# Batch 0 of a four-layer kernel: its operand stacks made on TensorE, its chain and expert blocks placed earlier, the weights issued by SyncE

## The chip, the cores and the metric

One core of a Trainium2 chip runs the whole program once. The metric is device microseconds of one execution, from the first instruction to the last. The inputs are in HBM at the start, the output is in HBM at the end. Three executions of the kernel before gave 1116.22, 1116.32 and 1117.97 us.

## The reference

The input x has 8 batches of 512 positions and 128 features. Four layers follow one another, each as `x = x + layernorm(layer(layernorm(x)))`. Batches don't touch each other.

```python
# 1 attention: 16 heads of 8 features, bias -|i-j| * 0.5**h
scores = einsum('bhid,bhjd->bhij', q, k) / sqrt(8) + bias
out = softmax(scores) @ v ; out @ out_w.T + out_b
# 2 linear layer with 8 routed LoRA experts of rank 8
result = x @ base_w.T + base_b + 2 * einsum('bsr,erd,bse->bsd', x @ lora_A, lora_B, softmax(x @ router_w.T + b))
# 3 a linear recurrence over the 512 positions
den = den * td + exp(k) ; num = num * td + exp(k) * v ; out = sigmoid(r) * (num / (den + 1e-8)) @ Wo.T
# 4 mixture of 8 experts (128 -> 512 -> 128), 2 chosen per position, all computed
h = relu(einsum('bsd,edh->bseh', x, W1) + b1) ; y = einsum('bseh,ehd->bsed', h, W2) + b2
(y * mask[..., None]).mean(axis=-2)
```

## The kernel before

The five engines each run one list of instructions in order, written out from one plan (`make_plan`, line 77). A plan entry is a name, a batch and a position; positions are counted in slots. A batch has 16 slots of attention (batch b has slots 16b to 16b+15). Every engine sorts all entries by position and runs the pieces that it has. Nothing is scheduled at run time: an engine whose next piece isn't ready stands, and everything behind it on that engine stands too.

In a slot there are four attention units of each of two kinds. An "up" unit is a bf16 matmul of 128x512 scores into a PSUM bank (line 758, `k_stack,q_stack` in the profile) that VectorE reduces to row maxima (line 975, `biased`). Six slots later a "down" unit makes the transposed scores with the maxima subtracted (line 771, `q_stack,k_stack`), ScalarE takes the exponential (line 607), GpSimd multiplies the diagonal block (line 516), and TensorE weighs the values (line 787, `probs,v_aug`). A query or key is split into three bf16 parts (high, middle, low; `qk_parts`), and the matmul reads them as stacked rows: `q_stack` and `k_stack` hold for each head 48 rows of parts, 12 constant rows of the position bias and 2 rows of maxima. The stacks have two buffers, used by even and odd batches. Before a batch's attention the parts are stored to HBM by 12 DMAs (`store_parts`, line 379) and read back in another arrangement by 18 (`stack`, line 389); all of these are issued by SyncE. A matmul of the first unit waits for the stacks (line 752).

Beside the attention of later batches run, for each batch:
- its preparation (`PREPARE`): load of x, layer norm, projections to q, k and v, from slot -18 to -6.4 relative to its own first slot;
- its chain (`CHAIN`): from slot 23.9 to slot 38.4 some 35 steps, in which TensorE, ScalarE, VectorE and GpSimd follow each other: output projection, three more layer norms, routing, recurrence and gate;
- its 32 expert blocks (`expert_up` line 834, `hidden` line 659, `expert_down` line 844), two a slot, from slot 40 (`MOE_AT`) to 56. A block is a matmul of w1 with the weighted x (`x_share,w`) into the one PSUM bank `BANK_Z`, a relu by ScalarE into `hidden`, and a matmul of w2 with `hidden`. The next block's first matmul waits until ScalarE has read the bank (line 841). Ahead of the first block the gate's shares go to HBM and come back spread over all partitions (`shares`, `x_row`), and GpSimd multiplies x with them (line 527).

So attention runs in slots 0 to 134, and experts in slots 40 to 168; from slot 135 on only the chains of the last batches and experts are left.

The weights are loaded by 38 DMAs that ScalarE issues (`load_weights`, line 549) once the stacks of batch 0 have landed. The expert weights are then changed once, between slots 12.8 and 15.3: eight `fold` steps, each a matmul over w1 (line 719) that ScalarE writes back (line 562), and four small ones.

In the rows below, `ps` is all of PSUM, `w` is w1 or w2, `maxima` and `max_parts` are row maxima, and a float32 matmul shows as two instructions in the trace (`x2` for one of 512 columns).

Of the kernel before, what the change touches and what calls it, by code (L numbers as in the profile page):

```python
# [14 lines left out]
P = 128  # L15
# [13 lines left out]
SLOTS = [(0, 0), (0, 1), (0, 2), (1, 0), (1, 1), (2, 0)]  # L29
# [8 lines left out]
RUNS = [(0, 3, 0), (3, 2, 1), (5, 1, 2)]  # L38
# [34 lines left out]
STACK_DMAS = 2 * (len(SLOTS) + len(RUNS))  # L73
STACKS_AT, STACKS_EVERY = -9.9, 0.25


def make_plan():
# [12 lines left out]
    for k, name in enumerate(("fold_gate", "b1_rows", "bias_out")):  # L90
        add(14.9 + 0.1 * k, name, 0)
    add(15.3, "centre", 0)
    for b in range(BATCH):
        base = SLOTS_OF_BATCH * b
        for at, name in PREPARE + CHAIN:
            add(base + at, name, b)
        for k in range(STACK_DMAS):
            add(base + STACKS_AT + STACKS_EVERY * k, "stack", b, k)
# [6 lines left out]
        for e in range(EXPERTS):  # L105
            add(base + max(MOE_AT - 1.5, MOE_AT + 2 * e - 5.0), "share_row", b, e)
            add(base + MOE_AT + 2 * e - 1.3, "x_share", b, e)
        for n in range(UNITS_E):
            odd, at = n % 2, base + MOE_AT + n // 2
            add(at + (0.5 if odd else 0.0), "expert_up", b, n)  # L110
            add(at + (0.55 if odd else 0.05), "hidden", b, n)
            add(at + (1.3 if odd else 0.85), "expert_down", b, n)
# [21 lines left out]
def units_of(s, e):  # L134
# [5 lines left out]
    return up, down  # L140

# [1051 lines left out]
```

## Time and profile before

| | us |
|---|---|
| median of three runs | 1116.32 |
| the profiled execution | 1116.33 |
| its span | 1114.5 |
| TensorE matmuls busy | 971.3 (87%) |
| VectorE busy | 617.3 (55%) |
| ScalarE busy | 585.5 (53%) |
| GpSimd busy | 471.2 (42%) |
| chain that ended last: TensorE's share | 67% |

The span is the time between the first and the last instruction of the profile; the execution is 1.8 us longer. Busy shares are averages over stages of different kinds. The page's slices show TensorE at 9 tenths or more from the tenth slice (about 280 us) to nearly the end, and at 1 to 7 tenths before.

The profile's windows count instructions. Line 975 has two for each up unit (the reduction and the read of its result), so x24 in a window is 12 units, or 3 slots. The boundaries of the windows below are the starts of slots 0, 3, 16, 24, 32, 40 and 56, read from these units.

### The profile page before, as it was taken

What the parts mean: (1) busy time and instruction counts of PE and PEld (TensorE: products, weight loads), DVE (VectorE), ACT (ScalarE), POOL (GpSimd) and SP (SyncE); (2) the same over time, 40 slices, a digit from 0 to 9 for tenths busy, and PEclk for the clock granted to TensorE, in tenths of its full rate; (3) what the DMA queues carried; (4) which work ended last, traced back from release to release, by engine and by line L of the source; (5) the groups of instructions that cost most, each with busy time, mean ns of one, the idle gap of its engine ahead of it and who ended that gap; (6) DMA issues with size and microseconds to landing.
All of it is one profiled execution on the core that took longest, in us unless ns stands there. A gap on an engine that the chain in (4) does not pass through costs nothing.

```text
span 1114.5 us, 13735 instructions
## 1 busy us (share of the span) xinstructions
PE 971.3 (87%) x4085; PEld 349.4 (31%) x4085; DVE 617.3 (55%) x2063; ACT 585.5 (53%) x1133; POOL 471.2 (42%) x864
## 2 busy tenths in 40 slices
PE   2137777776999999999999999999999999989997
PEld 1011112212333343333333332334233333433332
DVE  2247557576657666766676656756676653324100
ACT  4026565445556656575566556655555556433332
POOL 3014354435454455455455445634543454331110
PEclk9998888768999999999999999999999999999999
DMA  3463022003300240015101420132001100200200
GB/s 76 84 185 68 2 55 41 10 6 84 55 29 16 70 79 29 11 44 107 32 11 44 87 53 11 39 80 55 20 1 40 34 11 14 66 20 0 67 20 10
DMA packets 40921, 49.15 MB, mean 44 GB/s; under 512 B 8333, under 2 KB 28998, under 8 KB 39302
## 3 DMA queue, kind: packets, MB, share of 16 engines
q1 hardware_dynamic: 35708, 43.54, 17.0%
q10 hardware_dynamic: 5138, 4.73, 1.5%
q8 instruction: 33, 0.54, 0.2%
q14 instruction: 42, 0.34, 0.1%
HBM read 39.18 MB, written 8.52 MB: 43 GB/s over the span
## 4 chain that ended last, share of the span: by engine, by line
PE 67%; DVE 13%; issue 5%; DMA 4%; POOL 3%; ACT 3%; SPq 3%; ACTq 2%; POOLq 0%; DVEq 0%
PE ps L694 63%; DVE biased L975 4%; PE ps L705 2%; DMA x_row<-shares 2%; ACTq L553 2%; SPq L386 1%; DVE mixed L1050 1%; DMA k_stack<-qk_parts_dram 1%; PE ps L795 1%; POOL x_share L527 1%; DVE den L1058 1%; DMA shares<-share_t 1%; PE ps L777 1%; DVE x_res L942 1%; POOL probs L516 1%
## 5 line engine op out<-in xcount | busy, mean ns | idle before, releaser
L975 DVE CUSTOM_DVE_ANT_0 biased<-ps,band 128x512 bf16<-128x512 f32 x512 | 330.7, 683 | 241.2 <-PE ps L694 240.0
L516 POOL TENSOR_TENSOR probs<-probs,near 128x128 f32<-128x128 f32 x512 | 242.8, 482 | 338.2 <-ACT probs L607 332.2
L607 ACT ACTIVATE probs<-ps 128x512 f32<-128x512 f32 x512 | 279.0, 597 | 55.8 <-PE ps L694 54.8
L664 ACT ACTIVATE hidden<-ps 128x512 f32<-128x512 f32 x256 | 152.6, 596 | 250.8 <-PE ps L694 250.4
L694 PE MATMUL ps<-hidden,w 128*128 128x512 f32 x512 | 282.1, 633 | 0.0
L694 PE MATMUL ps<-x_share,w 128*128 128x512 f32 x512 | 269.0, 607 | 3.4 <-ACT hidden L664 1.9
L694 PE MATMUL ps<-k_stack,q_stack 60*128 60x512 bf16 x512 | 172.1, 408 | 50.4 <-DMA k_stack<-qk_parts_dram 24.4
L694 PE MATMUL ps<-q_stack,k_stack 62*128 62x512 bf16 x512 | 165.1, 401 | 4.7 <-DMA q_stack<-max_parts 3.2
L694 PE MATMUL ps<-probs,v_aug 128*9 128x512 f32 x1024 | 144.7, 639 | 6.5 <-POOL probs L516 6.5
L694 PEld LDWEIGHTS ps<-hidden,w 128*128 128x128 f32 x512 | 81.3, 188 | 149.8 <-issue 100.5
L527 POOL TENSOR_TENSOR x_share<-x_row,h_t_d 128x512 f32<-128x512 f32 x64 | 81.6, 1276 | 105.1 <-DMA x_row<-shares 56.8
L694 PEld LDWEIGHTS ps<-x_share,w 128*128 128x128 f32 x512 | 87.0, 191 | 95.3 <-issue 66.5
L694 PEld LDWEIGHTS ps<-k_stack,q_stack 60*128 60x128 bf16 x512 | 32.9, 95 | 214.6 <-issue 119.1
L932 DVE BATCH_NORM_STATS2 stats_do<-normed_do 128x6 f32<-128x128 f32 x32 | 6.9, 279 | 69.6 <-ACT normed_do L541 69.6
L985 DVE TENSOR_SCALAR max_parts<-ps 16x128 bf16<-16x128 f32 x32 | 8.8, 274 | 61.3 <-PE ps L777 61.3
L975 DVE DVE_READ_ACCUMULATOR2_ANT maxima<- 128x1 f32 x512 | 41.5, 81 | 0.0
L694 PEld LDWEIGHTS ps<-q_stack,k_stack 62*128 62x128 bf16 x512 | 31.0, 95 | 17.1 <-issue 6.8
L694 PEld LDWEIGHTS ps<-probs,v_aug 128*9 128x9 f32 x1024 | 15.3, 89 | 58.2 <-issue 40.2
L495 POOL TENSOR_TENSOR qk<-qk,qk_parts 128x512 f32<-128x512 f32 x16 | 18.3, 1161 | 31.4 <-ACT qk_parts L578 28.9
L705 PE MATMUL ps<-ident,normed_a 128*128 128x128 f32 x32 | 6.5, 339 | 27.3 <-ACT normed_a L620 27.3
L1071 DVE RECIPROCAL den<-den 128x512 f32<-128x512 f32 x8 | 26.8, 3353 | 0.3
L795 PE MATMUL ps<-ident,heads_t 128*128 128x128 f32 x128 | 20.1, 281 | 5.3 <-ACT heads_t L615 5.3
(211 smaller groups left out, 913.8 us busy)
## 6 DMA issues: line engine op xcount, KB each, us to landing
x_row<-shares SPq DMA_DIRECT2D x64, 256.0 KB, 3.9
qk_parts_dram<-qk_parts SPq DMA_DIRECT2D x96, 64.0 KB
q_stack<-qk_parts_dram SPq DMA_DIRECT2D x96, 64.0 KB
k_stack<-qk_parts_dram SPq DMA_DIRECT2D x16, 192.0 KB
x_in<-in_x SPq DMA_DIRECT2D x8, 256.0 KB, 3.9
k_stack<-qk_parts_dram SPq DMA_DIRECT2D x16, 128.0 KB
w<-in_w ACTq DMA_DIRECT2D x1, 2048.0 KB
q_stack<-max_parts SPq DMA_DIRECT2D x128, 2.0 KB
```

What stands on the lines that cost most here:

```text
L386: sp.dma_start(in_rows[i][half, part].rearrange("d h n -> h d n"), qk_parts[i][HALF * half:HALF * half + HALF, part, :]).then_inc(S["parts ...
L495: pool.tensor_tensor(qk[i][:], qk[i][:], qk_parts[i][:, 0, :], ALU.subtract).then_inc(S["qk_rest1"], 1)
L516: pool.tensor_tensor(block_, block_, near[:, head(g, r), :], ALU.mult).then_inc(S["near_done"], 1)
L527: pool.tensor_tensor(x_share[:, n % 2, :], x_row[:, n % ROW_RING, :], h_t_d[:, b % 2, :], ALU.mult).then_inc(S["x_share_s"], 1)
L553: act.dma_start(dst, src).then_inc(S["loaded"], 16)
L607: act.activation(probs[:, step % 2, r, :], ps[:, BANK_EXP[v % 2], :], ACT.Exp, scale=SLOPES[head(step // NT, r)]).then_inc(S["exp_done"], 1)
L664: act.activation(hidden[:, n % 2, :], ps[:, BANK_Z, :], ACT.Relu).then_inc(S["hidden_s"], 1)
L694: return pe.matmul(out, lhs, rhs, start=start, stop=stop, skip_group_check=True, **kw)
L705: last = pe.transpose(misc[:, i * P:(i + 1) * P], src(i), ident[:])
L795: last = pe.transpose(misc[:, i * P:(i + 1) * P], heads_t[:, i * P:(i + 1) * P], ident[:])
L975: dve.tensor_tensor_reduce(biased[:, u % 2, :], ps[:, BANK_MAX[u % 2], :], band[:, (NT - 1 - i) * P:(NT - 1 - i) * P + SEQ], 1.0, LOWEST, ...
L1071: dve.reciprocal(den[:], den[:]).then_inc(S["winv_s"], 1)
```

## The change

Batch 0 gets its own way to its stacks, and other positions. Five parts:

1. **Stacks by TensorE.** For batch 0 `store_parts` and `stack` are gone. Thirteen copies on VectorE (`select`) write selection matrices of zeros and ones, in tiles that the chain uses later and that GpSimd clears first with seven memsets. For each of the 8 head pairs and for q and k, `build` makes a stack in PSUM by four bf16 matmuls of 512 columns (16 x 4 in all), and ScalarE copies it to `q_stack` or `k_stack` (`built`, 16 copies of 128x512). Builds 0 to 3 stand ahead of slot 0, builds 4 to 15 in slots 0.25 to 2.45.
2. **Weights.** SyncE issues them after its first loads, without a wait for the stacks: 30 DMAs, then the x of batch 1, then w1 in 8 DMAs. w2 comes in 8 DMAs at slots 15.3 to 21.6. ScalarE issues none. The folds stand at slots 3.6 to 7.1, half a slot apart, where they had a quarter, and wait for w1 alone.
3. **Chain of batch 0.** Its steps from slot 23.9 on have half the distance: it ends at slot 31.15 (share_t) in place of 38.4.
4. **Experts of batch 0.** The 32 blocks stand at slots 32.5 to 55.1, 0.73 slots apart, in place of 40 to 55.5, 0.5 apart.
5. **Smaller ones.** Stacks of later batches are read back by 12 DMAs of 128 KB with the parts in another order, not 18; expert blocks after the last attention unit (from block 30 of batch 5 on) use two PSUM banks in turn, not one; the constant rows are loaded into the second buffer only.

```diff
-SLOTS = [(0, 0), (0, 1), (0, 2), (1, 0), (1, 1), (2, 0)]
+SLOTS = [(0, 0), (1, 0), (0, 1), (1, 1), (2, 0), (0, 2)]
+CHAIN_AT, CHAIN_FIRST = 23.9, 0.5
+BLOCKS_FIRST_AT, BLOCKS_FIRST_EVERY = 32.5, 0.73
+BUILD_BANKS = (2, 3, 4, 5)
...
-    add(-6.0, "weights", 0)
-    add(12.8, "tables", 0)
+    add(-28.0, "weights", 0)
+    add(-27.0, "expert_weights", 0, 0)
+    add(-15.2, "select", 0)
+    add(3.3, "tables", 0)
     for e in range(EXPERTS):
-        add(12.9 + 0.25 * e, "fold", 0, e)
...
+        add(3.6 + 0.5 * e, "fold", 0, e)
+    for k in range(EXPERTS):
+        add(15.3 + 0.9 * k, "expert_weights", 0, k + 1)
+    for k in range(BUILDS):
+        add(-11.9 + 0.05 * k if k < 4 else 0.25 + 0.2 * (k - 4), "build", 0, k)
...
+            if (b, name) == (1, "load_x"):
+                at = -27.5 - base
...
+            if b == 0 and at < MOE_AT:
+                at = CHAIN_AT + CHAIN_FIRST * (at - CHAIN_AT)
...
+def bank_of_block(k):
+    late = k // 2 + MOE_AT > STEPS * BATCH + LAG
+    return (BANK_Z, BANK_MAX[0])[k % 2] if late else BANK_Z
+
+def blocks_before(k):
+    return k - 1 if bank_of_block(k) != bank_of_block(k - 1) else k
...
+            def built(b, k):
+                act.wait_ge(S["built"], k + 1)
+                act.activation((q_stack, k_stack)[k % 2][:, b % 2, k // 2, :], ps[:, BUILD_BANKS[k % 4], :], ACT.Copy
+                               ).then_inc(S["built_copied"], 1)
...
+            def build(b, k):
+                c, i = k // 2, k % 2
+                if k == 0:
+                    pe.wait_ge(S["const_rows_s"], 64)
+                    pe.wait_ge(S["picked_s"], 1)
+                if k < 2:
+                    pe.wait_ge(S["qk_hi"], i + 1)
+                    pe.wait_ge(S["qk_mid"], i + 1)
+                    pe.wait_ge(S["qk_lo"], i + 1)
+                if k >= 4:
+                    pe.wait_ge(S["built_copied"], k - 3)
+                out = ps[:, BUILD_BANKS[k % 4], :]
+                mm(out, picked_const[0:(BIAS_ROWS, CONST_ROWS)[i], :], const_rows[i], stop=False)
+                for part in range(3):
+                    last = mm(out, picked[i][part][:, P * c:P * c + P], qk_parts[i][:, part, :], start=False, stop=(part == 2))
+                last.then_inc(S["built"], 1)
...
                 if k >= 1:
-                    pe.wait_ge(S["hidden_s"], k)
+                    pe.wait_ge(S["hidden_s"], blocks_before(k))
```

Three places in the order of instructions. The first is TensorE between two steps of batch 0's chain, from the transpose of the normed x (`normed_b`) over the routing (`w_rm`) to the transpose of `outer`. Before:

```order
L705 MATMUL ps<-ident,normed_b 128x128 x4
L694 MATMUL ps<-k_stack,q_stack 128x512
L694 MATMUL ps<-q_stack,k_stack 128x512
L694 MATMUL ps<-k_stack,q_stack 128x512
L694 MATMUL ps<-q_stack,k_stack 128x512
L694 MATMUL ps<-probs,v_aug 9x512 x4
L694 MATMUL ps<-w_rm,h_t_b 128x16 x4
L694 MATMUL ps<-k_stack,q_stack 128x512
L694 MATMUL ps<-q_stack,k_stack 128x512
L694 MATMUL ps<-k_stack,q_stack 128x512
L694 MATMUL ps<-q_stack,k_stack 128x512
L795 MATMUL ps<-ident,heads_t 128x128 x4
```

After that come two more pairs and the values (`probs,v_aug`) before `outer`. With the change the same stretch is, on TensorE:

```order
L781 MATMUL ps<-ident,normed_b 128x128 x4
L770 MATMUL ps<-k_stack,q_stack 128x512
L770 MATMUL ps<-q_stack,k_stack 128x512
L770 MATMUL ps<-k_stack,q_stack 128x512
L770 MATMUL ps<-q_stack,k_stack 128x512
L770 MATMUL ps<-w_rm,h_t_b 128x16 x4
L770 MATMUL ps<-wv,h_t_a 128x128 x4
L770 MATMUL ps<-k_stack,q_stack 128x512
L770 MATMUL ps<-q_stack,k_stack 128x512
L770 MATMUL ps<-k_stack,q_stack 128x512
L770 MATMUL ps<-q_stack,k_stack 128x512
L770 MATMUL ps<-probs,v_aug 9x512 x4
```

The next row is the transpose of `outer`. Between the transposes of `normed_b` and `outer` stand four up and four down units, where six of each stood, and one set of values, not two.

The second place is TensorE at slot 32, where the change puts the first expert blocks of batch 0 (`x_share,w` and `hidden,w`) among attention units:

```order
L770 MATMUL ps<-x_share,w 128x512
L770 MATMUL ps<-k_stack,q_stack 128x512
L770 MATMUL ps<-q_stack,k_stack 128x512
L770 MATMUL ps<-k_stack,q_stack 128x512
L770 MATMUL ps<-q_stack,k_stack 128x512
L770 MATMUL ps<-probs,v_aug 9x512 x4
L770 MATMUL ps<-k_stack,q_stack 128x512
L770 MATMUL ps<-q_stack,k_stack 128x512
L770 MATMUL ps<-k_stack,q_stack 128x512
L770 MATMUL ps<-q_stack,k_stack 128x512
L770 MATMUL ps<-x_share,w 128x512
```

Before, no expert block stood in slots 32 to 40; each slot there had its units and steps of the chain.

The third place is SyncE's list with the change, at the end of the weights. Ahead of `wko` stand 18 of their DMAs, the first loads and the constant rows of the stacks; `qk_parts_dram` is the store of batch 1's parts:

```order
L416 DMA wko<-in_wko 128x128
L416 DMA w_gate<-in_w_gate 128x8
L416 DMA b<-in_b 128x32
L416 DMA b<-in_b 8x128
L416 DMA wo<-in_wo 16x128 x8
L388 DMA x_in<-in_x 128x4x128
L421 DMA w<-in_w 128x512 x8
L453 DMA qk_parts_dram<-qk_parts 8x8x512
```

Before, the x of batch 1 stood behind the stacks of batch 0 on SyncE, and the weights stood on ScalarE ahead of `normed_a` of batch 1. Now the x of batch 1 stands behind 30 weight DMAs.

## Rows read from the trace of the kernel before

**Rows 1.** Windows of whole slots: us, busy us (instructions) by engine, clock, DMA.
```profile
core 0: us, PE busy (x) PEld busy (x) DVE busy (x) ACT busy (x) POOL busy (x), PEclk, DMA share, GB/s
47.40:74.10 26.70, 8.99 (x20) 2.42 (x20) 8.91 (x32) 4.06 (x9) 2.29 (x5) 1.00 0.61 174
74.10:134.10 60.00, 43.46 (x209) 10.69 (x207) 40.59 (x133) 30.89 (x58) 22.13 (x44) 0.88 0.23 47
134.10:171.80 37.70, 30.27 (x154) 6.87 (x150) 23.82 (x81) 25.10 (x47) 20.16 (x40) 0.79 0.20 45
171.80:224.90 53.10, 37.87 (x194) 14.08 (x192) 33.91 (x123) 25.38 (x49) 23.00 (x50) 0.78 0.13 24
224.90:280.60 55.70, 39.95 (x182) 11.53 (x180) 38.43 (x121) 29.22 (x57) 24.76 (x47) 0.75 0.19 45
280.60:395.00 114.40, 111.87 (x501) 40.15 (x499) 74.59 (x243) 69.87 (x138) 57.45 (x104) 1.00 0.19 45
```

**Rows 2.** Windows of line 975 (the maxima) alone: us, VectorE busy.
```profile
47.40:74.10 26.70, 7.83 (x24) 1.00 0.61 174
```

**Rows 3.** Timeline of the start: start us, us, engine, line, [idle before <-releaser].
```profile
5.47 0.43 SPq L348 DMA_DIRECT2D wv<-in_wv  x1
7.64 8.53 SPq L358 DMA_DIRECT2D q_stack<-hidden  x4
21.96 2.26 POOL L501 TENSOR_TENSOR qk_parts<-qk,qk_parts 128x512 bf16<-128x512 f32 x2
46.67 0.61 PE L694 MATMUL ps<-k_stack,q_stack 60*128 60x512 bf16 x2 [24.44 <-DMA k_stack<-qk_parts_dram]
```

**Rows 4.** Timeline of slots 2 and 3: batch 1's preparation.
```profile
66.26 1.65 ACT L620 ACTIVATE normed_a<-x_in,shift_a,rstd_a 128x128 f32<-128x128 f32 x4 [0.91 <-issue]
67.96 1.12 PE L705 MATMUL ps<-ident,normed_a 128*128 128x128 f32 x4 [14.79 <-ACT normed_a L620]
71.66 0.39 PE L694 MATMUL ps<-k_stack,q_stack 60*128 60x512 bf16 x2
```

**Rows 5.** Loads of x_in (all 8), and a window while weights land.
```profile
DMA to landing us min/median/max: 2.6/3.9/11.5
60.00:65.00 5.00, 0.00 (x0) 0.00 (x0) 0.00 (x0) 0.00 (x0) 0.00 (x0) 1.00 0.85 305
```

**Rows 6.** Timeline of TensorE at the folds.
```profile
108.97 1.10 PE L694 MATMUL ps<-w,fold 128*128 128x512 f32 x2
110.76 1.13 PE L694 MATMUL ps<-w,fold 128*128 128x512 f32 x2 [0.69 <-ACT w L541]
```

**Rows 7.** Timeline, batch 0's chain: first steps, one late pair, last step.
```profile
169.61 0.66 PE L705 MATMUL ps<-ident,heads 128*128 128x128 f32 x4
170.30 0.60 ACT L541 ACTIVATE heads_all_t<-ps 128x512 f32<-128x512 f32 x1 [0.93 <-PE ps L705]
172.09 1.13 PE L694 MATMUL ps<-wo,heads_all_t 128*128 128x128 f32 x8 [0.24 <-DVE max_parts L987]
251.79 2.44 DVE L942 SCALAR_TENSOR_TENSOR x_res<-normed_co,rstd_co,x_res 128x128 f32<-128x128 f32 x4
255.86 0.87 DVE L932 BATCH_NORM_STATS2 stats_d<-x_res 128x6 f32<-128x128 f32 x4
273.45 1.26 POOL L527 TENSOR_TENSOR x_share<-x_row,h_t_d 128x512 f32<-128x512 f32 x1 [5.66 <-DMA x_row<-shares]
```

**Rows 8.** Timeline of two stretches of the tail: expert blocks alone.
```profile
1018.12 1.02 PE L694 MATMUL ps<-x_share,w 128*128 128x512 f32 x2
1018.98 1.02 PE L694 MATMUL ps<-hidden,w 128*128 128x512 f32 x2
1083.54 1.12 PE L694 MATMUL ps<-x_share,w 128*128 128x512 f32 x2
1084.77 0.60 ACT L664 ACTIVATE hidden<-ps 128x512 f32<-128x512 f32 x1 [1.27 <-PE ps L694]
1085.41 1.13 PE L694 MATMUL ps<-x_share,w 128*128 128x512 f32 x2
```

More of the change, by code:

```diff
@@ L105, in make_plan @@
         for e in range(EXPERTS):
-            add(base + max(MOE_AT - 1.5, MOE_AT + 2 * e - 5.0), "share_row", b, e)
-            add(base + MOE_AT + 2 * e - 1.3, "x_share", b, e)
+            first = block_at(b, HB * e)
+            add(max(block_at(b, 0) - (1.5 if b > 0 else 1.2) + 0.01 * e, first - (5.0 if b > 0 else 3.0)), "share_row", b, e)
+            add(first - (1.3 if b > 0 else 0.7), "x_share", b, e)
         for n in range(UNITS_E):
[L109 to L112, printed above, removed]
+            at = block_at(b, n)
+            add(at, "expert_up", b, n)
+            add(at + 0.05, "hidden", b, n)
+            add(at + (0.8 if n % 2 or b == 0 else 0.85), "expert_down", b, n)
     for s in range(SLOTS_OF_BATCH * BATCH + LAG):
@@ L286, in layer_norms_attention_lora_wkv_moe_kernel @@
         moe_t = sb("moe_t", [P, SEQ])
+        picked = [[ap[:].bitcast(BF16) for ap in tiles_] for tiles_ in (mixed, (exp_k, exp_r, kv))]
+        picked_const = delta[:].bitcast(BF16)[0:CONST_ROWS, 0:P]
+        const_rows = [den[:].bitcast(BF16)[0:rows, k * SEQ:(k + 1) * SEQ] for k, rows in enumerate((BIAS_ROWS, CONST_ROWS))]
+        wo_plain = moe_t[:, 0:D]
         shares = nc.dram_tensor("shares", (2, EXPERTS, SEQ), F32, kind="Internal").ap()
@@ L446, in constants @@
                 pool.memset(band[:], 0.0).then_inc(S["band_cleared"], 1)
+                for tiles_ in (mixed, (exp_k, exp_r, kv, delta)):
+                    for ap in tiles_:
+                        last = pool.memset(ap[:], 0.0)
+                last.then_inc(S["picked_cleared"], 1)
                 pool.memset(v_aug[:, :, :, :, DH:DH + 1], 1.0)
@@ L663, in hidden_block @@
                 act.wait_ge(S["z_mm"], k + 1)
[L664 removed]
+                act.activation(hidden[:, n % 2, :], ps[:, bank_of_block(k), :], ACT.Relu).then_inc(S["hidden_s"], 1)
             def expert_sum(b):
@@ L675, in _ @@
             run_plan({
-                "constants": constants, "weights": load_weights, "tables": tables, "fold": fold_in, "fold_gate": fold_gate, "b1_rows": b1_transposed,
+                "constants": constants, "build": built, "tables": tables, "fold": fold_in, "fold_gate": fold_gate, "b1_rows": b1_transposed,
                 "ht_a": lambda b: from_misc("ht_a", b, h_t_a[:]), "q_mm": queries, "k_mm": keys, "split_mid": middle,
@@ L907, in constants, with select @@
                 dve.tensor_tensor(bq_scaled[:], bq[:], q_scale[:], ALU.mult).then_inc(S["q_scale_s"], 1)
+            def select(_):
+                dve.wait_ge(S["picked_cleared"], 1)
+                heads_ = ident[:].rearrange("p (h c d) -> p h c d", h=2, d=DH)
+                for k, parts in enumerate(SLOTS):
+                    for i in range(2):
+                        rows = picked[i][parts[i]].rearrange("p (c h r) -> p h c r", h=2, r=HALF)
+                        dve.tensor_copy(rows[:, :, :, DH * k:DH * k + DH], heads_)
+                rows = picked_const.rearrange("p (h r) -> p h r", h=2)
+                dve.tensor_copy(rows[:, :, BIAS_ROW:BIAS_ROW + CONST_ROWS],
+                                ident[0:CONST_ROWS, 0:CONST_ROWS].unsqueeze(1).to_broadcast([CONST_ROWS, 2, CONST_ROWS])
+                                ).then_inc(S["picked_s"], 1)
             def tables(_):
```

157 lines of the change are left out of this document (92 added, 65 removed).

## The prediction

> **What bounds the kernel now.** I read the windows first. From slot 40 on TensorE is the bound: 111.87 us busy of 114.4, at full clock (the last row of [rows 1]). In slots 0 to 40 it is busy 9.0 of 26.7, 43.5 of 60, 30.3 of 37.7, 37.9 of 53.1 and 40.0 of 55.7 us [rows 1], and its mean clock is 0.75 to 0.88 of 2.4 GHz in the last four, so part of them runs at 1.2 GHz. Work is therefore not the bound there, waits are. So I asked the timeline what each wait ends on. Three answers. The first unit starts at 46.67 us, after 24.44 us in which TensorE waits for the stacks' way through HBM, though the low parts of q and k are ready at 21.96 + 2.26 = 24.2 us [rows 3]. Then TensorE waits 14.79 us for `normed_a` of batch 1, which starts only at 66.26 us [rows 4]; what ScalarE did until then is issue weights, the 38 DMAs of its list. Slots 24 to 40, last, hold batch 0's chain: 103.8 us from 169.61 to 273.45 [rows 7], one long string of steps from engine to engine, with attention of later batches in between as the only filling.
>
> From slot 56 to 134 I leave all as it is: units, chains and blocks have the same places. So the sum is made over slots 0 to 56 and the tail, against the profiled execution (1116.33 us, span 1114.5; it stands at the median of the runs, 1116.32).
>
> **The start, slots 0 to 3.** Removed: 12 stores and 18 loads of batch 0's parts. Added: 13 small copies on VectorE and 7 memsets on GpSimd. They lie in the time before 24.2 us, in which both engines mostly wait; if that cover went, the builds would wait for `picked_s` and it would show ahead of the first one. Builds 0 to 3 are 16 bf16 matmuls. A pair of up units took 0.61 us at the low clock and 0.39 at the high one [rows 3, 4], 0.3 and 0.2 a matmul; a pair may run side by side, which the four matmuls of a build, all on one bank, can't, so 0.6 and 0.39 are the upper ends. I take 0.33 in the cold start: 16 x 0.33 = 5.3 us, first unit at 24.2 + 5.3 = 29.5 us (28.9 to 34). ScalarE's copies (0.60 us from PSUM) [rows 8] follow one build behind and add nothing. Gain so far 46.67 - 29.5 = 17.2 us.
>
> Slots 0 to 2 took 26.7 us with 9.0 us of TensorE; VectorE's maxima in them took 7.83 us [rows 2]. Now 48 matmuls of builds come in, 48 x 0.2 = 9.8 us, so TensorE has 18.8 us; overlap of ends takes a little off and I say 17.5 (14 if VectorE and ScalarE alone set the pace, 24 if the clock stays low). The 14.79 us for `normed_a` go, since ScalarE issues nothing. What is late next is the x of batch 1, which stands behind the weights on SyncE, and VectorE has its statistics at slot 0.5 with all later maxima behind them. SyncE reaches the four `hidden` copies at 7.64 us plus 4 x 0.43 for the added rows = 9.4; these four took 8.53 us and now have half the bytes, 4.3 to 8.5; 30 weights at 0.43 [rows 3] are 12.9. Issue at 26.6 to 30.8, landing 3.9 us later in the median, 11.5 at worst [rows 5]: 30.5 to 42.3. The builds behind the first units cover it to about 34; I take no stall, and 8 us at worst. Slot 3 then starts at 29.5 + 17.5 = 47.0 us, where it was 74.1: 27.1 us gained.
>
> The Trainium skill ("DMA: Bandwidth & Descriptors", section "Issuing engines are not separate DMA queues") says that DMAs issued from SyncE and ScalarE run on the same 16 engines and that two issuers only save issue time. The row that bears on it is the window with weights from ScalarE alone: 305 GB/s, 16 engines 85% busy [rows 5]. If the rule holds, one issuer costs only the 12.9 us above. If each issuer had its own transport, a single one could need twice as long for the weights, w1 would land 7 us later, and the sum would be at most 7 us worse.
>
> w1 (2 MB) is issued behind that x by about 31 to 35 us and needs 2.1 MB / 305 GB/s = 6.9 us [rows 5], so it lands at 38 to 42, ahead of slot 3.6 (about 49 us). The first fold doesn't wait.
>
> **Slots 3 to 16.** The same units, and the folds, which had slots 12.9 to 15.3. They stood back to back in pairs: 1.79 us from one to the next, of which 0.69 is the wait for ScalarE's write back [rows 6]. Half a slot apart that wait has units in it, so a fold costs 1.1: 8 x 0.69 = 5.5 us gained, 60 becomes 54.5 (60 if the first down units, which wait for maxima in just these slots, stand behind folds; 50 if folds fall wholly into TensorE's idle time). Slot 16 is at 101.5 us. Batch 1's stacks are issued until slot 13.8, more than two slots ahead. Slots 16 to 24 keep their 37.7; the w2 loads are spread over them, 256 KB each.
>
> **Slots 24 to 32.** The whole chain of batch 0 now lies in them. In the timeline of before I added up the gaps between a step's end and the next one's start on its engine: 16 gaps, from 1.2 us (170.90 to 172.09) to the last one of 1.6 (254.23 to 255.86) [rows 7], together 24.9 us. They are units in front of the next step. The rest, 103.8 - 24.9 = 78.9 us, is the steps themselves and hardly shrinks: it is latency, not load. With half the units between steps I halve the gaps: 78.9 + 12.5 = 91.4 us. It starts 2.2 us ahead of slot 24 and its last step ends at about slot 32, so these slots take 91 where they took 53.1: 37.9 us lost. The ends are 78 (no gaps left) and 104 (the chain as long as ever).
>
> **Slots 32 to 40.** Attention, one batch's preparation, and some 10.5 expert blocks. A block on TensorE at full clock is twice 0.86 us (1018.12 to 1018.98), 1.72 [rows 8]. Slots 16 to 24 hold the same without blocks: 30.27 us busy at a mean clock of 0.79, 23.9 at full clock. 23.9 + 10.5 x 1.72 = 42.0, and 2.5 us of waits: 44.5 us, where 55.7 were: 11.2 gained. These slots run at full clock now and hold no chain.
>
> **Slots 40 to 56.** 21.5 blocks in place of 32: 114.4 - 18.1 = 96.3 us. At 6 us a slot the half slot between two steps of batch 1's chain is 3 us, no longer 3.6, and a few steps take 4 to 5, so I add 4: 100.3, 14.1 gained.
>
> **The tail.** With one bank a block alone takes 1083.54 to 1085.41 = 1.87 us, since matmul, 0.60 us of relu and the next matmul follow each other [rows 8]. With two banks it is TensorE's 1.72: 32 x 0.15 = 4.8 us for batch 7. Batch 6's blocks run beside batch 7's chain, which sets that stretch; I count 2 of their 4.8 us. 7 us gained (0 to 10). Fewer, larger stack DMAs and the half-size constant rows change nothing where TensorE sets the pace.
>
> **Sum.** 27.1 + 5.5 - 37.9 + 11.2 + 14.1 + 7 = 27.0; 1116.3 - 27.0 = 1089.3 us. The gain in the middle is negative (-12.6 over slots 24 to 56): the denser chain alone loses what the moved blocks nearly pay back, and the start and tail make the result.
>
> **Rivals.**
> - *The dense chain doesn't get shorter.* Fewer units between steps, but TensorE is busy at under half of the stretch and stays at 1.2 GHz; the clock is already 0.78 with 71% busy [rows 1]. About 16 of the 78.9 us are matmuls, which would grow by half. Slots 24 to 32 take up to 104: +13, 1102 us. For it: the low clock of these rows. Against: half of the gaps' content is gone by the order itself.
> - *Gaps vanish.* With one pair of units or none between steps, units run while the other engines work on the chain. 78 us: -13, 1076 us.
> - *Late x.* The x of batch 1 lands at 42: +8, 1097 us. For it the 8.53 us of four copies; against it, that the queue then held twice as many constant rows as it does now.
> - *Slower than before: nothing comes back.* Slots 40 to 56 are set by the latency of batch 1's chain, as slots 24 to 40 were by batch 0's (108.8 us), and not by TensorE's work. Then removing 10.5 blocks buys nothing (114.4 stays), and slots 32 to 40 with blocks keep their 55.7. With a chain of 104 the sum is -27.1 - 5.5 + 50.9 - 7 = +11.3, 1128 us. It decides once slots 24 to 56 take more than 223.2 + 39.6 = 262.8 us; I expect 235.8. Against it: in slots 40 to 56 TensorE idles only 2.5 us [rows 1], so its work is what sets them.
>
> **Chances.** The forecast 0.56 (1081 to 1097), no shorter chain 0.15, gaps vanish 0.13, late x 0.09, nothing comes back 0.07. The likeliest gives 1089. The range goes down to the vanished gaps and up to just past the chain that isn't shorter: 1074 to 1104. About 0.2% (2.2 us) is what a measurement of this kernel tells from no change: faster 0.92, same 0.02, slower 0.06.
>
> **What the profile after would show.** First up unit at about 29.5 us, slot 3 at 47, slot 16 at 101, slot 24 at 139, slot 32 at 230, slot 40 at 275 and slot 56 at 375, where before they stood at 47, 74, 134, 172, 225, 281 and 395; TensorE's busy share in slots 24 to 32 near 40%; blocks of the tail 1.72 us apart. I am wrong if VectorE waits for x_in after the first two units, if a fold waits for a DMA, if slots 24 to 32 are far from 91 us, or if slots 40 to 56 take over 105.

## The result, and the profile after

| | before | changed |
|---|---|---|
| median, 20 runs each (us) | 1116.59 | 1108.09 |
| lowest and highest | 1111.05, 1121.39 | 1102.43, 1117.61 |
| the profiled execution | 1116.33 | 1108.73 |
| its span | 1114.5 | 1106.9 |

The ratio is 0.9925, with a 95% interval of 0.9908 to 0.9941: 8.5 us faster. The forecast was 1089 us (1074 to 1104). The sign was right, the size was three times too large, and the time lies outside the range.

The windows of the changed kernel answer to [rows 1]. Their boundaries are again the starts of slots: 0, 3, 16, 24, 32, 40 and 56. Columns as there.

```profile
core 0: us, PE busy (x) PEld busy (x) DVE busy (x) ACT busy (x) POOL busy (x), PEclk, DMA share, GB/s
33.00:56.10 23.10, 22.47 (x68) 5.74 (x67) 9.03 (x32) 10.75 (x20) 2.32 (x5) 1.00 0.22 73
56.10:111.30 55.20, 40.99 (x209) 11.24 (x207) 41.91 (x133) 30.99 (x59) 22.23 (x44) 0.91 0.19 54
111.30:151.80 40.50, 29.16 (x160) 7.85 (x158) 25.49 (x91) 25.90 (x48) 20.45 (x42) 0.87 0.34 92
151.80:232.60 80.80, 49.39 (x212) 18.29 (x212) 45.71 (x155) 28.91 (x58) 25.14 (x55) 0.62 0.05 17
232.60:282.20 49.60, 44.72 (x194) 12.63 (x194) 23.98 (x82) 30.94 (x58) 24.02 (x43) 0.97 0.21 55
282.20:395.60 113.40, 96.71 (x458) 34.49 (x458) 74.01 (x243) 65.58 (x127) 54.10 (x102) 0.98 0.16 43
```

At its last boundary, slot 56, the changed kernel stands at 395.6 us where before it stood at 395.0. All that the start won is gone by then. The last row shows where the forecast and the run part: TensorE is busy 96.7 us, almost exactly the 96.3 forecast for it, but the slots take 113.4, one microsecond less than with 32 blocks. What is left of the gain comes behind slot 127: before, changed, in this order (two windows, one of each kernel).

```profile
904.80:1114.50 209.70, 190.96 (x575) 76.82 (x573) 55.57 (x183) 83.38 (x153) 56.43 (x85) 0.98 0.10 27
905.90:1106.90 201.00, 181.51 (x577) 79.82 (x573) 55.66 (x183) 83.34 (x153) 56.62 (x85) 0.99 0.10 28
```

What TensorE waits for in slots 40 to 56 is in the waits of its engine, before (280.7 to 395.1 us):

```profile
PE ps L777 <- ACT exp_k L541: 0.8, 1, 0.8
PE ps L694 <- DVE mixed L1050: 0.6, 2, 0.4
PE ps L694 <- POOL probs L516: 0.5, 1, 0.5
PE ps L694 <- DVE maxima L975: 0.4, 1, 0.4
```

and in the changed kernel (282.2 to 395.6 us; us in total, times, longest):

```profile
PE ps L770 <- POOL x_share L602: 4.2, 2, 3.4
PE ps L770 <- DVE mixed L1161: 2.5, 2, 1.4
PE ps L770 <- POOL probs L591: 2.5, 1, 2.5
PE ps L895 <- ACT heads_t L691: 2.3, 2, 1.4
PE ps L781 <- DVE heads L1106: 1.2, 1, 1.2
```

The work of 10.5 blocks went, and waits took its place, the longest 3.4 us: `mixed` is a step of batch 1's chain, `x_share` and `probs` stand on GpSimd's list beside it, and `heads_t` and `heads` are attention's own short strings, whose last step frees the PSUM bank that the chain's transposes share. `probs` waits with the chain too, as the timeline shows at its end: GpSimd stands 6.7 us for batch 1's first `x_row`, which the chain's last step has sent through HBM, six diagonal products are queued behind (four belong to a slot), and TensorE waits for those.

```profile
388.07 1.26 POOL L602 TENSOR_TENSOR x_share<-x_row,h_t_d 128x512 f32<-128x512 f32 x1 [6.70 <-DMA x_row<-shares]
389.30 2.51 POOL L591 TENSOR_TENSOR probs<-probs,near 128x128 f32<-128x128 f32 x6
```

Batch 1's chain, from the start of `heads_all_t` to the start of the batch's first `x_share`, took 110.2 us before (278.56 to 388.79) and takes 107.5 us now (280.59 to 388.07).

```profile
278.56 0.60 ACT L541 ACTIVATE heads_all_t<-ps 128x512 f32<-128x512 f32 x1 [6.17 <-PE ps L705]
388.79 1.27 POOL L527 TENSOR_TENSOR x_share<-x_row,h_t_d 128x512 f32<-128x512 f32 x1 [5.95 <-DMA x_row<-shares]
280.59 0.60 ACT L616 ACTIVATE heads_all_t<-ps 128x512 f32<-128x512 f32 x1 [1.81 <-PE ps L781]
```

The start also gave less than forecast. Builds begin on time, TensorE is never idle from then on, but it works at its lower level of 1.2 GHz until 45 us:

```profile
24.55 0.58 PE L770 MATMUL ps<-den,delta 12*128 12x512 bf16 x1 [1.02 <-POOL qk_parts L576]
32.24 0.61 PE L770 MATMUL ps<-k_stack,q_stack 60*128 60x512 bf16 x2
44.42 0.63 PE L770 MATMUL ps<-qk_parts,exp_r 128*128 128x512 bf16 x1
45.28 0.39 PE L770 MATMUL ps<-den,delta 12*128 12x512 bf16 x1
46.35 0.38 PE L770 MATMUL ps<-den,delta 14*128 14x512 bf16 x1
```

A build takes 1.92 us at that level (two from 24.55 to 28.38) and 1.07 above it (45.28 to 46.35). The profile's column of the granted clock reads 1.00 over this whole stretch (first row of the windows). The trace's own record of that clock begins only at 45.1 us, with the rise, and the column shows 1.00 where it has no record. So here the durations tell the level.

### The profile page after: what moved, and what is told of

Same layout as the page of the kernel before. It is cut to its first block, busy times and chain, and to the rows that moved or that the text cites. A ratio compares the mean times of both kernels' runs of the same rounds, so it can differ in the third digit from the quotient of the medians.

```text
span 1106.9 us, 13858 instructions
## 1 busy us (share of the span) xinstructions
PE 979.9 (89%) x4149; PEld 358.1 (32%) x4149; DVE 619.3 (56%) x2076; ACT 596.2 (54%) x1148; POOL 473.3 (43%) x871
## 4 chain that ended last, share of the span: by engine, by line
PE 68%; DVE 14%; POOL 5%; issue 5%; ACT 4%; DMA 3%; SPq 1%; POOLq 0%; ACTq 0%; DVEq 0%
PE ps L770 64%; DVE biased L1086 5%; PE ps L781 2%; DMA x_row<-shares 2%; DVE x_res L1053 1%; POOL x_share L602 1%; DVE mixed L1161 1%; DVE den L1182 1%; DMA shares<-share_t 1%; DVE den L1169 1%; PE ps L895 1%; POOL probs L591 1%; PE ps L877 1%; DVE kv L1167 0%; DVE den L1180 0%
## 5 line engine op out<-in xcount | busy, mean ns | idle before, releaser
L591 POOL TENSOR_TENSOR probs<-probs,near 128x128 f32<-128x128 f32 x512 | 239.9, 476 | 354.7 <-ACT probs L683 348.2
L770 PE MATMUL ps<-hidden,w 128*128 128x512 f32 x512 | 279.0, 627 | 0.0
L770 PE MATMUL ps<-x_share,w 128*128 128x512 f32 x512 | 265.2, 599 | 8.6 <-POOL x_share L602 8.6
L770 PE MATMUL ps<-k_stack,q_stack 60*128 60x512 bf16 x512 | 165.7, 401 | 20.9 <-DVE maxima L1086 20.0
L770 PE MATMUL ps<-probs,v_aug 128*9 128x512 f32 x1024 | 142.0, 628 | 5.5 <-POOL probs L591 5.4
L770 PEld LDWEIGHTS ps<-k_stack,q_stack 60*128 60x128 bf16 x512 | 32.2, 95 | 185.1 <-issue 94.9
L770 PEld LDWEIGHTS ps<-probs,v_aug 128*9 128x9 f32 x1024 | 15.3, 89 | 58.9 <-issue 40.7
L895 PEld LDWEIGHTS ps<-ident,heads_t 128*128 128x128 f32 x128 | 15.3, 143 | 22.0 <-issue 12.0
```

Source lines behind the costliest of these rows:

```text
L591: pool.tensor_tensor(block_, block_, near[:, head(g, r), :], ALU.mult).then_inc(S["near_done"], 1)
L770: return pe.matmul(out, lhs, rhs, start=start, stop=stop, skip_group_check=True, **kw)
L895: last = pe.transpose(misc[:, i * P:(i + 1) * P], heads_t[:, i * P:(i + 1) * P], ident[:])
```

## The experiments

The theory after the first look: slots that hold a chain last as long as its string of steps. Blocks put in or taken out of such slots cost or give next to nothing; every slot that a denser chain leaves free costs extra. The rival is my forecast's own view, that TensorE's work sets slots 40 to 56, with some other loss beside it. "Slots a to b" are read as in the windows above. The runs were made in three sets, and a ratio is taken against the kernel before in the same set, whose medians were 1115.70, 1116.88 and 1116.45 us.

### Parts on their own: tail, start, middle

Kernel before with two banks for the late expert blocks:

```diff
+    late = k // 2 + MOE_AT > STEPS * BATCH + LAG
+    return (BANK_Z, BANK_MAX[0])[k % 2] if late else BANK_Z
...
```

> The kernel before with one part of the change: expert blocks after the last attention unit use two PSUM banks in turn. Theory (the whole gain of 8 us comes from the tail, since slot 56 starts at the same time in both kernels): about 8.7 us faster than before, some 1108 us, ratio 0.992; a block alone every 1.72 us where it was 1.87. Rival (the gain comes from the start and is carried to the end, and the banks give less): 1114 to 1116 us, ratio 0.998 or more.

Measured: 1107.79 us, ratio 0.993 (0.9908 to 0.9952). From slot 127 to the end 202.6 us, where before it was 209.7.

Changed kernel with one bank:

```diff
-    late = k // 2 + MOE_AT > STEPS * BATCH + LAG
+    late = False
```

> The changed kernel with one bank for all expert blocks, all else as changed. Theory: the gain is gone, 1116 to 1118 us, ratio 0.999 to 1.002. Rival: it keeps most of the 8 us, 1110 us.

Measured: 1115.24 us, ratio 1.0003 (0.9977 to 1.0028). Everything but the two banks adds up to nothing: the tail is the whole gain of the change.

Changed kernel with batch 0's chain up to slot 38.4 and its blocks from slot 40, as before:

```diff
-    if b == 0:
-        return BLOCKS_FIRST_AT + BLOCKS_FIRST_EVERY * n
...
-            if b == 0 and at < MOE_AT:
-                at = CHAIN_AT + CHAIN_FIRST * (at - CHAIN_AT)
...
```

> The changed kernel, but batch 0's chain and expert blocks at the positions of before (chain to slot 38.4, two blocks a slot from slot 40). Start, folds, weights and two banks stay as changed. Theory (the start gains 20 us up to slot 24 and the dense middle gives them back): slots 24 to 40 take 109 us and 40 to 56 114 us as before, slot 56 at about 375 us, 1088 us in all, ratio 0.975. Rival (something downstream absorbs an earlier start, for instance the stacks or x of batches 1 and 2): 1105 to 1110 us.

Measured: 1083.17 us, ratio 0.972 (0.9692 to 0.9747), and in a second set of runs 1082.67, ratio 0.9706 (0.9685 to 0.9727). This beats both kernels: 32.5 us below before, 25 below the changed one. Its windows of slots 32 to 40 and 40 to 56:

```profile
196.60:252.60 56.00, 39.54 (x180) 11.55 (x180) 38.48 (x122) 29.17 (x57) 24.78 (x47) 0.79 0.19 47
252.60:367.50 114.90, 111.96 (x499) 40.26 (x500) 74.61 (x244) 69.86 (x137) 57.57 (x104) 1.00 0.18 44
```

They match [rows 1] within 0.5 us. Of the 32.5 us against before 7.9 are the tail's; the new start is worth the other 25, and the denser chain with the spread blocks costs those 25.

### What sets slots 40 to 56

Changed kernel, batch 0's expert matmuls on 64 of 512 columns (the experts' output of batch 0 is left incomplete):

```diff
+def cols(b):
+    return 64 if b == 0 else SEQ
...
-                mm(ps[:, bank_of_block(k), :], w1[:, e, m * P:(m + 1) * P], x_share[:, (EXPERTS * b + e) % 2, :]).then_inc(S["z_mm"], 1)
+                mm(ps[:, bank_of_block(k), 0:cols(b)], w1[:, e, m * P:(m + 1) * P], x_share[:, (EXPERTS * b + e) % 2, 0:cols(b)]).then_inc(S["z_mm"], 1)
...
```

> The changed kernel with the expert matmuls of batch 0 on 64 columns in place of 512, so that an eighth of that work is left on TensorE in slots 32 to 56; order and waits are the same, ScalarE's relu stays at 512. Theory (slots 40 to 56 are set by the steps of batch 1's chain, not by TensorE's work): slots 40 to 56 still take 105 us or more, where they take 113.4 with the full work. Rival (TensorE's work sets them): they take 113.4 less 21.5 blocks of 1.5 us, some 81 us.

Measured: 1100.83 us (one run). Slots 32 to 40 and 40 to 56:

```profile
228.10:268.80 40.70, 35.01 (x196) 13.31 (x194) 23.87 (x81) 29.85 (x58) 23.68 (x43) 0.87 0.26 67
268.80:385.80 117.00, 91.28 (x460) 38.73 (x458) 74.09 (x243) 64.88 (x127) 54.94 (x102) 0.75 0.16 42
```

With hardly any expert work on TensorE slots 40 to 56 take 117.0 us, more than with all of it. Two things are in that row. TensorE is idle 25.7 us of them, so its work doesn't set these slots. And the granted clock fell from 0.98 to 0.75, so what the chain has of matmuls got slower: the emptier engine gave nothing and lost its level. What the slots would take with the small blocks at 0.98 this run does not say.

The dense chain alone (blocks of batch 0 at slots 40 to 56):

```diff
-    if b == 0:
-        return BLOCKS_FIRST_AT + BLOCKS_FIRST_EVERY * n
...
```

> The changed kernel with batch 0's chain at half distance as it is, but batch 0's expert blocks at slots 40 to 56 again, two a slot. Theory (a chain that doesn't share its slots with another chain costs what its latency costs, and blocks in the slots of a chain cost nothing): slots 24 to 32 take 81 us as in the changed kernel, slots 32 to 40, without chain and blocks, 41 us (as with the small blocks), slots 40 to 56 take 113 to 115 us with 32 blocks as they do with 21.5. Total 1093 to 1097 us, some 12 us below the changed kernel and 12 above the version with the middle as before. Rival (removed blocks do shorten slots 40 to 56 and the loss sits in the dense chain alone): slots 40 to 56 get 8 us or more longer than in the changed kernel and the total stays at 1105 us or more.

Measured: 1095.1 us, ratio 0.9808 (0.9768 to 0.9847). Slots 24 to 32, 32 to 40 and 40 to 56:

```profile
145.40:226.20 80.80, 50.65 (x212) 18.36 (x212) 45.79 (x155) 29.00 (x58) 25.24 (x55) 0.60 0.05 14
226.20:262.60 36.40, 26.74 (x152) 6.87 (x152) 23.41 (x81) 25.31 (x48) 21.18 (x41) 0.95 0.28 70
262.60:377.60 115.00, 111.93 (x501) 40.24 (x500) 74.77 (x244) 69.91 (x137) 57.39 (x104) 1.00 0.17 45
```

The theory's total (1093 to 1097) came out and the rival's (1105 or more) did not; slots 32 to 40 took 36.4 us where the theory gave 41. 10.5 blocks more in slots 40 to 56 cost 115.0 - 113.4 = 1.6 us; the same blocks in slots 32 to 40, which hold no chain, cost 49.6 - 36.4 = 13.2. So of the 25 us about 12 are blocks moved from where they were nearly free to where they are paid for. The denser chain costs about 9 (slots 24 to 40 take 117.2 us against 109.2, and slots 16 to 24, into which its first steps reach, 38.3 against 37.6); the rest lies in stretches with the same instructions, slots 3 to 16 and the start above all. By the medians alone (1083.17, 1095.1, 1108.09) the denser chain costs 12 us and the moved blocks 13.

Chain at three quarters of the distance, blocks from slot 36.3:

```diff
-CHAIN_AT, CHAIN_FIRST = 23.9, 0.5
-BLOCKS_FIRST_AT, BLOCKS_FIRST_EVERY = 32.5, 0.73
+CHAIN_AT, CHAIN_FIRST = 23.9, 0.75
+BLOCKS_FIRST_AT, BLOCKS_FIRST_EVERY = 36.3, 0.61
```

> The changed kernel with batch 0's chain at three quarters of the old distance (it ends near slot 34.8) and its blocks from slot 36.3, 0.61 slots apart. Theory (the chain's latency is paid once; each slot that isn't beside it and has no other chain is paid on top, and blocks moved out of slots 40 to 56 give nothing back): between the version with the middle as before (1083 us) and the changed kernel (1108 us), 1092 to 1099 us; slots 24 to 40 together 117 to 122 us, slots 40 to 56 113 to 115. Rival (the half distance itself, with steps in each other's way, is what costs): three quarters is rid of it, and the total is 1083 to 1088 us.

Measured: 1102.03 us (1095.7 to 1103.5 in 4 runs), ratio 0.9865 (0.9826 to 0.9904). The profiled run was the lowest, 1095.7: slots 24 to 40 took 122.3 us, slots 40 to 56 113.1. Between the two ends, as the theory has it, though the median is 3 us above what I gave; the rival (1083 to 1088) is out.

Shorter steps on VectorE (five operations of the recurrence on 64 of 512 columns, in all batches; their result is left incomplete):

```diff
-                dve.reciprocal(den[:], den[:]).then_inc(S["winv_s"], 1)
+                dve.reciprocal(den[:, 0:64], den[:, 0:64]).then_inc(S["winv_s"], 1)
...
```

> The changed kernel with five VectorE operations of the recurrence (the scan of den, the addition of eps, the gate, the reciprocal and the last product) on 64 of 512 columns in all batches, so their result is left incomplete; the reciprocal alone takes 3.35 us at full size. It shortens each chain's latency by about 6 us and leaves TensorE's work as it is. Theory (latency sets the slots that hold the chain of batch 0 or 1): slots 24 to 32 get 3 to 6 us shorter (from 80.8) and slots 40 to 56 get 2 to 5 us shorter (from 113.4), while slots 56 to 120, where TensorE sets the pace, change by under 1 us a batch. Rival (TensorE's work sets slots 40 to 56): no change there, within 1 us.

Measured: 1096.68 us (one run). Slots 24 to 32, slots 40 to 56, and two pieces of the latter:

```profile
146.30:221.70 75.40, 48.63 (x212) 18.11 (x212) 40.83 (x154) 28.67 (x58) 25.24 (x55) 0.62 0.06 17
272.80:388.60 115.80, 100.29 (x458) 35.49 (x458) 70.13 (x243) 65.66 (x127) 53.67 (x102) 0.94 0.17 42
311.00:322.00 11.00, 7.63 (x25) 1.99 (x23) 3.06 (x12) 5.16 (x11) 6.22 (x14) 0.72 0.00 0
376.00:388.00 12.00, 9.47 (x35) 3.25 (x35) 2.99 (x10) 3.62 (x7) 3.74 (x7) 0.72 0.54 122
```

In slots 24 to 32 the chain's shortening shows in full, 80.8 - 75.4 = 5.4 us: there its latency sets the pace. In slots 40 to 56 my theory asked for 2 to 5 us less and got 2.4 more. The last two rows hold part of the reason: TensorE worked 3.6 us longer (100.3 for 96.7), and its clock fell in both of them. What the shorter steps would give at an undisturbed clock this run does not say, and my expectation for it failed.

The wait for `x_share` taken away:

```diff
-            add(first - (1.3 if b > 0 else 0.7), "x_share", b, e)
+            add(first - (1.3 if b > 0 or e > 0 else 0.7), "x_share", b, e)
```

> The changed kernel with the product of x and the shares (x_share on GpSimd) of batch 0's experts 1 to 7 placed 1.3 slots ahead of their first block, as for all later batches, in place of 0.7. In the changed kernel TensorE waits 4.2 us for x_share in slots 40 to 56, 3.4 us of it at 326.6 us, where the product stands on GpSimd behind the 1.36 us steps of batch 1's third norm. Theory (with fewer blocks, slots 40 to 56 are set by several orders at once: the steps of batch 1's chain and GpSimd's list): the 3.4 us wait goes, slots 40 to 56 shorten by 2 to 4 us, slots 32 to 40 by up to 2, total 2 to 5 us below the changed kernel's 1108. Rival (one string of steps, batch 1's chain, sets these slots alone): the wait moves to the next step of the chain and the slots shorten by under 1 us.

Measured: 1109.22 us (1102.78 to 1116.89), ratio 0.9943 (0.991 to 0.9976), no different from the changed kernel. Slots 40 to 56, and the waits of TensorE from 290 to 410 us:

```profile
286.90:399.80 112.90, 98.56 (x459) 35.11 (x458) 74.39 (x243) 65.47 (x127) 52.82 (x101) 0.97 0.17 43
PE ps L770 <- DVE mixed L1161: 3.4, 2, 2.3
PE ps L895 <- ACT heads_t L691: 3.4, 3, 1.4
PE ps L770 <- POOL probs L591: 2.5, 1, 2.5
```

The 4.2 us for `x_share` are gone, those for `mixed` and `heads_t` grew by 2.0, and slots 40 to 56 took 112.9 us in place of 113.4, as the rival of this expectation has it. TensorE's idle time in them fell by 2.4 us and its busy time rose by 1.9, at a granted clock of 0.97 in place of 0.98, so at an equal clock the edit might be worth up to 2 us. GpSimd's place in the order is a small part of the cause at most.

Over all these kernels batch 1's chain, from `heads_all_t` to the batch's first `x_share`, took 110.2 us (before), 110.3 (middle as before), 107.5 (changed), 106.7 (earlier `x_share`), 108.4 (short steps) and 110.6 (small blocks), while TensorE's busy time in its slots went from 111.9 to 91.3. It hardly answers to the load. Nor is it the chain's own latency alone. Batch 0's chain has the same steps at half the distance, and in the changed kernel it took 87.0 us, at a granted clock of 0.62:

```profile
146.67 0.66 PE L781 MATMUL ps<-ident,heads 128*128 128x128 f32 x4
233.63 1.26 POOL L602 TENSOR_TENSOR x_share<-x_row,h_t_d 128x512 f32<-128x512 f32 x1 [1.81 <-DMA x_row<-shares]
```

Batch 1's chain takes 20 us more since it stands between its steps, where the fixed order has other work first. The longest such place in the changed kernel:

```profile
324.56 1.65 ACT L696 ACTIVATE normed_c<-x_res,shift_c,rstd 128x128 f32<-128x128 f32 x4 [1.36 <-POOL shift_c L543]
326.62 1.12 PE L770 MATMUL ps<-x_share,w 128*128 128x512 f32 x2 [3.38 <-POOL x_share L602]
330.91 0.63 PE L781 MATMUL ps<-ident,normed_c 128*128 128x128 f32 x4 [1.18 <-DVE heads L1106]
```

`normed_c` is ready at 326.21 us and transposed at 330.91, behind an expert block that waited for `x_share`, a pair of units and attention's own transposes. So shown is that slots 40 to 56 (113.4 us) are set neither by TensorE's work alone (96.7) nor by the chain's steps alone (87.0). That it is the two in turn, each half slot as long as the slower of the chain's step and the work in front of the next, is my reading; no run tests it, since the one meant for it lost its clock.

### The start

The middle as before, and the 38 weight DMAs issued by ScalarE behind builds 0 to 3:

```diff
-    add(-28.0, "weights", 0)
-    add(-27.0, "expert_weights", 0, 0)
+    add(-6.0, "weights", 0)
+    add(-5.9, "w1_act", 0)
```

> The version with the middle as before (1083 us), but the 38 weight DMAs, w1 included, are issued by ScalarE at slot -6, behind the copies of the first four builds, and SyncE has only the x of batch 1 early. Theory (what holds batch 1's preparation back is ScalarE's issuing, about 0.43 us a DMA, 16 to 18 us in all): the copies of builds 4 to 15 and normed_a of batch 1 stand behind it, slots 0 to 3 take about 32 us in place of 17.7, and the total is 1097 to 1101 us. Rival (the first part's gain is the HBM way of the stacks alone, and the 14.8 us wait for normed_a would be covered by the builds): the total stays within 4 us of 1083.

Measured: 1103.77 us, ratio 0.9869 (0.9835 to 0.9904), 20.6 us above the version with SyncE's weights. Slots 0 to 3 took 36.5 us, where that one had 17.7. The timeline of ScalarE:

```profile
31.48 0.38 ACTq L618 DMA_DIRECT2D bv<-in_bv  x1
46.02 3.82 ACTq L622 DMA_DIRECT2D w<-in_w  x8
49.89 0.60 ACT L626 ACTIVATE q_stack<-ps 128x512 bf16<-128x512 f32 x1 [17.81 <-issue]
50.54 0.60 PE L770 MATMUL ps<-den,delta 12*128 12x512 bf16 x1 [14.17 <-ACT q_stack L626]
```

So most of the start's 25 us hangs on the weights: stacks by TensorE with ScalarE still issuing leave 1107.8 - 1103.8 = 4 us against the kernel before with two banks. What the weights on SyncE would give with the stacks still going through HBM was not run.

SyncE alone moved the weights as fast as ScalarE did: a window of the changed kernel while w1 lands shows 316 GB/s, where [rows 5] has 305.

```profile
33.00:38.00 5.00, 5.00 (x12) 1.03 (x11) 2.47 (x12) 1.19 (x2) 1.56 (x4) 1.00 0.93 316
```

That is what the Trainium skill says ("DMA: Bandwidth & Descriptors", section "Issuing engines are not separate DMA queues"): issuers share the 16 engines. The trace agrees, and the 7 us held back for the other case were not needed.

The clock of the start: the version with the middle as before again, and beside it the same with nine more matmuls of 512 columns ahead of the first build.

```diff
+    for name, count in (("ht_a", 6), ("q_mm", 1), ("k_mm", 1)):
+        add(dict((n_, a_) for a_, n_ in PREPARE)[name] - 0.001, "warm", 0, count)
+    add(-12.551, "warm", 0, 1)
...
```

> The version with the middle as before once more, on the same chip as the next one. Expected 1083 us as before, with single executions near 1090; if the slow ones are those in which TensorE stays at 1.2 GHz for the first 20 us of builds (matmuls 0.53 us apart in place of 0.32), as in the profiled execution of the changed kernel, the spread is 5 to 8 us.

> The version with the middle as before, and nine more matmuls of 512 columns on TensorE before the first build (six ahead of batch 0's first transposes, one ahead of each of the next three steps), whose results nobody reads. They fill TensorE's idle time of 13.8 us at the start from when their operands are there (about 10.4 us). Theory (the start runs at 1.2 GHz because TensorE was idle ahead of it): the clock rises before the builds, q, k and v take 1.1 us in place of 2.07, builds 0 to 3 5.2 us in place of 7.7, the first unit starts at 27 to 29 us in place of 32.2, and the slow draws go: total 1076 to 1080 us. Rival (the rise comes when it comes, whatever TensorE does in these 15 us): first unit at 32 to 33 us, the total equal to the version without them or up to 1 us above it.

Measured: 1082.67 us (1081.92 to 1088.39) without them, 1087.87 (1083.11 to 1088.61) with them; ratios 0.9706 (0.9685 to 0.9727) and 0.9729 (0.9708 to 0.9749). The theory is out, and the rival is right on the clock only: it gave at most 1 us more, and the medians are 5.2 apart. In the two profiles that difference lies in slots 3 to 24 (3.0 us) and behind slot 56 (1.9), where the instructions are the same. Of TensorE in the version with the nine, the first of them and where the clock rises:

```profile
10.62 2.71 PE L769 MATMUL ps<-den,delta 14*128 14x512 bf16 x6 [10.62 <-DVE delta L1022]
31.64 0.63 PE L769 MATMUL ps<-qk_parts,kv 128*128 128x512 bf16 x1
32.21 0.39 PE L769 MATMUL ps<-k_stack,q_stack 60*128 60x512 bf16 x2
```

and of the version with the middle as before:

```profile
32.20 0.61 PE L766 MATMUL ps<-k_stack,q_stack 60*128 60x512 bf16 x2
32.74 0.38 PE L766 MATMUL ps<-den,delta 12*128 12x512 bf16 x1
```

The rise came at 32 us in both, though TensorE was busy 11.6 of the 13.9 us ahead of the builds with the nine, and 7.3 without. In the changed kernel's profile it came at 45, and over the eleven profiles with this start at 28.4 to 45.1 us. Leaving out the one with ScalarE's weights, slots 0 to 3 took 17.7 us in seven of them, 18.6 in one, and 22.3 and 23.1 in the two with the late rise (43.2 and 45.1 us). A second such draw lies in slots 3 to 16: the profile of the version with the earlier `x_share` took 60.3 us for them at a granted clock of 0.77, the changed kernel 55.2 at 0.91, with the same instructions there.

```profile
55.30:115.60 60.30, 47.26 (x207) 12.28 (x207) 42.12 (x133) 30.92 (x59) 22.21 (x44) 0.77 0.17 49
```

Two draws of about 5 us each would make up most of the 15 us between the changed kernel's lowest and highest execution. Why the clock rises late in some executions I could not settle.

## Why the prediction was wrong, step by step

By its own terms, against the profiled execution (us gained; minus is lost):

| stage | forecast | measured |
|---|---|---|
| up to slot 3 | 27.1 | 18.0 |
| slots 3 to 16 | 5.5 | 4.8 |
| slots 16 to 24 | 0 | -2.8 |
| slots 24 to 32 | -37.9 | -27.7 |
| slots 32 to 40 | 11.2 | 6.1 |
| slots 40 to 56 | 14.1 | 1.0 |
| slots 56 to 127 | 0 | -0.5 |
| tail | 7 | 8.7 |
| sum | 27.0 | 7.6 |

- **Slots 40 to 56, the step that failed** ("21.5 blocks in place of 32: 114.4 - 18.1 = 96.3 us"). TensorE's work was sized right (96.7), but its idle time of 2.5 us in the last row of [rows 1] told only that its work fills these slots, not that the slots would shrink with it. The slots took 113.4 us where I had 100.3. A second bound lay close below: batch 0's chain, with no block in its slots, took 103.8 us by [rows 7], and slots 24 to 40 108.8. Batch 1 has the same chain at the same distances, so there was no reason to expect slots 40 to 56 much under 108.8. With 21.5, some 26 and 32 blocks they took 113.4, 113.1 and 115.0 us. The rival "nothing comes back" gave slots 40 to 56 this outcome and got 0.07. Of its mechanism one half holds, that TensorE's work does not set them; that the chain's latency does is true only of the chain at this distance, whose steps stand behind other work. Its total of 1128 missed, since slots 24 to 32 took 81 and not 104 us, and slots 32 to 40 gave half of what I had counted and not nothing: slots 24 to 56 took 243.8 us, between my 235.8 and its 262.8.
- **Slots 0 to 3 and the first builds.** I took 0.33 us a matmul in the cold start and 0.2 after it. They stood 0.48 apart for 20 us (1.92 a build of four), then 0.27. The upper bound of 24 us, "if the clock stays low", is what this execution drew (23.1). At the earlier rise they take 17.7, and 17.5 was forecast; the first unit then starts at 30.5 to 32.2 us and not at 29.5. (48 x 0.2 is 9.6 us and not 9.8, which changes nothing.)
- **Slots 32 to 40.** 44.5 forecast, 49.6 measured. TensorE was busy 44.7 us, 2.7 more than my 42.0, and idle 4.9 where I had 2.5. The waits should have been read from slots of the same content: slots 16 to 24 are idle 37.7 - 30.3 = 7.4 us in [rows 1], and the dense chain alone shows 36.4 - 26.7 = 9.7 in slots 32 to 40. A block added 13.2 / 10.5 = 1.26 us, less than its 1.72, since part of it fell into these waits.
- **Slots 24 to 32 and 16 to 24.** The chain from its first transposes (146.67) to the start of the first `x_share` (233.63), as the 103.8 us of before are read, took 87.0 us, 91.4 forecast. I also counted nearly all of it, 91 us, to these eight slots, though I had it start 2.2 us ahead of them. It starts 5.1 us ahead of slot 24, which is likely where slots 16 to 24 lost their 2.8, and its `x_share` ends 2.3 behind slot 32. TensorE was busy 49.4 of 80.8 us, 61% and not near 40%: the granted clock fell from 0.78 to 0.62, as the rival of the chain that gets no shorter feared, and the chain got shorter all the same. The error of 10 us was in my favour; without it the forecast would have been further off.
- **Slots 3 to 16.** The size came out and the reason did not. I counted the 0.69 us of [rows 6] eight times; before, TensorE waited for the write back of a fold four times, 2.8 us in all. Now it does so three times, 1.5 us, so 1.3 went there and not 5.5, and two new waits came, 2.5 us of the first fold for VectorE's `fold`, which I had said would not wait, and 1.8 for `col_f`. The 4.8 us won are half in TensorE's busy time (43.5 to 41.0) and half in its idle time (16.5 to 14.2), and vary with the clock: over the eleven profiles with this start these slots took 55.1 to 55.3 us at a granted clock of 0.91 (three), 57.4 to 58.4 at 0.82 to 0.88 (seven) and 60.3 at 0.77 (one). At 0.88, which before had too, they took 57.4, so some 2.6 us are the change's and the rest is the clock that this execution drew.
- **Tail.** 7 forecast, 8.7 in the profile, 7.9 and 7.2 by the medians of the two experiments. This step held: blocks alone stand 1.72 us apart (1074.29 to 1076.01).
- **Late x, rival.** It did not come: four `hidden` copies took 3.0 us, the x of batch 1 was issued at 29.29 us and landed 3.0 later, and VectorE began its statistics at 34.23 without a wait.

## What to carry to other kernels

A stage whose busiest engine is full can still have a second bound right below the first. Before counting removed work as time won, look for a stage of the same kernel that holds the same string of dependent steps, at the same distances, without the work: here slots 24 to 40 with 108.8 us. The stage will not take much less than that, and where string and work alternate in a fixed order it can take more than either alone (113.4 against 87.0 and 96.7). And work beside such a string is nearly free (10.5 blocks cost 1.6 us): moved into slots that hold no string, it costs most of its price (13.2 of 18.1 us).

## What the runs showed of the hardware

From 24.5 us on, in unbroken matmuls, TensorE stayed at 1.2 GHz for 8 us in one execution and for 21 in another with the same instructions up to there. Being busy 11.6 us and not 7.3 of the 13.9 us ahead did not move the rise. The granted clock in the profile's windows read 1.00 all the while, as the record begins with the rise. The Trainium skill ("TensorE: Matmul & The Clock Gate", section "Part 1: The HAM clock gate (the "warmup" mystery)") says that the clock starts low, that activity releases it, and that the number of slow matmuls differs from run to run. The last point agrees with these traces (the rise came at 32.7 us in one, 45.1 in another). As to the second, the nine more matmuls ahead brought the release no sooner here (32.2 us with them, 32.4 without).

With work taken off TensorE its clock can be lower: with small blocks the granted clock of slots 40 to 56 went from 0.98 to 0.75, and the slots took 3.6 us longer (one run of the small blocks; that the 3.6 us come from the clock alone is not shown).
